# A two-layer attention kernel on one core: task placement over ticks, half ticks of the second attention, part transfers, and the sequence loop written out

**Profiler page.** One profiled execution on the slowest core, in us unless ns is written; L12 is line 12 of the kernel. 1 busy time (PEld: TensorE's weight loads), 2 busy tenths in 40 slices (PEclk: granted clock), 3 DMA queues, 4 the chain that ended last, 5 costly groups with the idle time before them and its releaser, 6 DMA issues. The chain is left out here.

```text
span 3961.3 us, 67447 instructions
## 1 busy us (share of the span) xinstructions
PE 3169.1 (80%) x20864; PEld 1662.4 (42%) x20864; DVE 2004.2 (51%) x5450; ACT 1558.8 (39%) x3241; POOL 1073.6 (27%) x1482
## 2 busy tenths in 40 slices
PE   4877878788787887878878788787878878788767
PEld 2544444444444444444444344443444444444422
DVE  3345455455545554554555555545545555455455
ACT  2433434334343343534434344343443434344344
POOL 1432232323223232232322313222132231323120
PEclk9998889888798888988989889888988989889886
DMA  2010020100101001010010101101010020100120
GB/s 65 18 39 20 10 47 13 42 16 15 41 16 41 13 15 41 16 47 8 20 37 16 47 8 39 24 10 47 8 47 16 10 47 13 44 13 13 41 46 4
DMA packets 102986, 105.81 MB, mean 27 GB/s; under 512 B 35524, under 2 KB 81988, under 8 KB 99404
## 3 DMA queue, kind: packets, MB, share of 16 engines
q1 hardware_dynamic: 102604, 101.07, 10.6%
HBM read 68.77 MB, written 29.88 MB: 25 GB/s over the span
## 5 line engine op out<-in xcount | busy, mean ns | idle before, releaser
L1125 DVE TENSOR_REDUCE mx<-sc 128x1 f32<-128x512 f32 x1024 | 642.4, 679 | 251.7 <-PE sc L1442 250.8
L854 ACT ACTIVATE pt<-sc 128x512 f32<-128x512 f32 (+3 forms) x1024 | 392.2, 435 | 765.9 <-PE sc L1361 764.9
L877 ACT ACTIVATE pt<-sc 128x512 f32<-128x512 f32 x1024 | 555.8, 602 | 340.4 <-PE sc L1435 339.9
L1071 DVE CUSTOM_DVE_ANT_0 junk<-sc,relkey 128x128 bf16<-128x128 f32 (+3 forms) x1024 | 464.3, 487 | 370.0 <-PE sc L1337 236.0
L1442 PE MATMUL sc<-KS,QS 48*128 48x512 bf16 x1024 | 287.1, 433 | 317.7 <-issue 187.1
L703 POOL COPY psums<-pt 128x128 f32<-128x128 f32 x256 | 74.7, 295 | 1331.2 <-ACT pt L854 1331.0
L1276 PE MATMUL pj<-xnT,wqkv 128*128 128x512 f32 x512 | 376.3, 826 | 44.5 <-ACT y L800 37.6
L707 POOL TENSOR_TENSOR psums<-psums,pt 128x256 f32<-128x256 f32 (+1 forms) x512 | 306.8, 622 | 334.8 <-ACT pt L854 334.8
L707 POOL TENSOR_TENSOR psums<-pt 128x384 f32<-128x384 f32 x256 | 252.3, 1007 | 507.8 <-ACT pt L854 506.6
L1435 PE MATMUL sc<-QS,KS 51*128 51x512 bf16 x1024 | 262.7, 415 | 133.7 <-DVE mx L1071 109.6
L1358 PE MATMUL sc<-QH,KH 64*128 64x256 f32 (+2 forms) x1024 | 281.6, 434 | 89.1 <-DVE mx L1071 54.6
(11 more groups left out here) (130 smaller groups left out, 5195.5 us busy)
## 6 DMA issues: line engine op xcount, KB each, us to landing
rbc<-scr_r SPq DMA_DIRECT2D x128, 256.0 KB, 4.0
scr_p<-y SPq DMA_DIRECT2D x320, 64.0 KB
QS<-scr_p SPq DMA_DIRECT2D x32, 384.0 KB, 6.1
KS<-scr_p SPq DMA_DIRECT2D x32, 384.0 KB, 5.5
QM<-mrow SPq DMA_DIRECT2D x512, 2.0 KB
QS<-nrow SPq DMA_DIRECT2D x384, 2.0 KB
x_in<-in_L_attn_x SPq DMA_DIRECT2D x16, 256.0 KB, 2.8
scr_p<-tanh SPq DMA_DIRECT2D x64, 64.0 KB
```

Of the source, the lines that this page charges most:

```text
L854: act.activation(pt[:, base + OFFS[k]:base + OFFS[k] + WIDTH[k]], sc[tile_bank("st0", m)][:, c0:c0 + WIDTH[k]], ACT.Exp, scale=SLOPES[2 * ...
L877: act.activation(pt1[:, GS * (m % 2) + 2 * j + h, :], sc[tile_bank("st1", 2 * n + h)][:, :], ACT.Exp, scale=float(DS) ** -0.25).then_inc(s ...
L1071: dve.tensor_tensor_reduce(out=junk[:, m % 2, 0:width], in0=sc[tile_bank("mx0", m)][:, 0:width], in1=relkey[:, T - width:T], scale=1.0, sc ...
L1125: dve.reduce_max(mx1[:, g % 2, at:at + 1], sc[tile_bank("mx1", 2 * t + h)][:, :], AXIS.X).then_inc(s_mxd1, 1)
```

**Timings so far.**

| what | value |
|---|---|
| median of 3 runs | 3957.96 us (3951.04 to 3959.59) |
| the profiled execution's own time, its span | 3963.12 us, 3961.3 us |
| PE busy | 3169.1 us (80%) |
| DVE, ACT, POOL busy | 2004.2 (51%), 1558.8 (39%), 1073.6 us (27%) |
| mean granted TensorE clock | 0.873 of full speed |
| instructions executed | 67447 |
| instruction queues (q8, q14) | 3.21 MB and 1.52 MB |
| DMA issues `scr_p<-y`, `scr_p<-tanh` | 320 and 64, of 64 KB each |
| DMA issue `KS<-scr_p` | 32, of 384 KB, 5.5 us to landing |

**Task.**

```python
xn = _layernorm(x)
x = x + attn0(xn) + ffn0(xn)      # attn0: 16 heads of 64, causal, rel * slope added, softmax, @ v, @ w_out
xn = _layernorm(x)
x = x + attn1(xn) + ffn1(xn)      # attn1: 16 half heads of 8 after rope, softmax(q k d**-0.25) @ v,
                                  #        o1 - lam * o2, rms norm, @ Wo.T
# ffn: x + 0.5 * (silu(layernorm(x) @ w1 + b1) @ w2 + b2), both weights dequantised from int32
```

**Change tried.** The positions of tasks in ticks are new; transposes, vector steps, GpSimd steps and stores of one task now have ticks of their own. Each tick's steps of the second attention are issued in two halves with other work between. The stores of parts are a task of their own, one transfer a slot in place of two; the small row transfers are merged in the same way. The loop is gone: all bodies are written out.

```diff
-FIRST_LOOPED, LAST_LOOPED = 3, NB - 2
-ROPE_AT = (45, 46)
-STACK_AT = (48, 50)
-VALS_AT, HT1_AT = 50, 51
-L1_AT, L1_TICKS = 52, 28
-TAIL_AT = 80
-OT_AT, OUT_AT = 83, 84
+ROPE_AT = (46, 47)
+STORE_AT = (45, 49)
+STACK_AT = (50, 51)
+VALS_AT = 49
+HT1_AT = 51
+L1_AT = 54
+L1_TICKS = 28
+TAIL_AT = 82
+TURN3_AT = 83
+OT_AT = 86
+OUT_AT = 87
+TURN_ROPE_AT = (47, 48)
...
-KEY_LAG = GU + 5          # 13
-HEADS_AT = GU + 1         # 9
-TURN_AT = GU + 4          # 12
-NORM_LAG = 3
+KEY_LAG = 14
+HEADS_AT = 9
+TURN_AT = 10
+NORM_LAG = 4
...
+    steps = range(L1_STEPS * m // L1_TICKS, L1_STEPS * (m + 1) // L1_TICKS) if m < L1_TICKS else range(0)
+    return steps if part is None else steps[part:part + 1]
...
         def pipeline(engine, body):
-            for b in range(-1, FIRST_LOOPED):
-                body(Seq(b))
-            with engine.Fori(0, LAST_LOOPED - FIRST_LOOPED + 1) as j:
-                body(Seq(FIRST_LOOPED, j))
-            for b in range(LAST_LOOPED + 1, NB + 2):
+            for b in range(-1, NB + 2):
                 body(Seq(b))
...
+            def store_parts(i, w):
+                stack_used = ready(i.upto(64, 0))
+                for c in range(3):
+                    part_there = ready(i.upto(6, 3 * w + c + 1))
+                    if w == 0 and c == 0:
+                        hold(sp, s_stk, stack_used)
+                    sp.wait_ge(s_part, part_there)
+                    for slot in PART_SLOTS[w][c]:
+                        rows = scr_p[w, DS * slot:DS * (slot + 1)]
+                        sp.dma_start(rows.rearrange("d s t -> s d t"), parts[w][c]).then_inc(s_pst[w], 16)
+
             def stack(i, w):
-                for c in range(3):
-                    sp.wait_ge(s_part, i.upto(6, 3 * w + c + 1))
-                    for slot in PART_SLOTS[w][c]:
-                        for h in range(2):
-                            rows = scr_p[w, h, DS * slot:DS * (slot + 1)]
-                            sp.dma_start(rows.rearrange("d s t -> s d t"), parts[w][c][HALF * h:HALF * (h + 1), :]).then_inc(s_pst[w], 16)
-                stored, stack_used = ready(i.upto(32 * SLOTS, 32 * SLOTS)), ready(i.upto(L1N, 0))
+                stored, stack_used = ready(i.upto(16 * SLOTS, 16 * SLOTS)), ready(i.upto(L1N, 0))
                 sp.wait_ge(s_pst[w], stored)
                 hold(sp, s_st1, stack_used)
...
# TensorE, one tick of four (r is the tick's place in a head pair)
-                        if r == 3 and old is not None:
-                            key_scores0(old, p1, 2)
-                        second_attention(b, n)
-                        if old is not None:
-                            key_scores0(old, p1, (None, 0, 1, 3)[r])
+                        second_attention(b, n, 0)
+                        p, i = b.pair(s, 1)
+                        if i is not None:
+                            key_scores0(i, p, 2)
+                        others(b, n)
+                        second_attention(b, n, 1)
+                        p, i = b.pair(s, 0)
+                        if i is not None:
+                            minus_max(i, p)
```

More of the change, by code:

```diff
@@ L95, with l1_chunk @@
 TICKS = 4 * NPAIR
-FIRST_LOOPED, LAST_LOOPED = 3, NB - 2
[L98 to L104, removed]
-ROPE_AT = (45, 46)
-STACK_AT = (48, 50)
-VALS_AT, HT1_AT = 50, 51
-L1_AT, L1_TICKS = 52, 28
-FFN1_AT, FB_AT = 53, 58
-TAIL_AT = 80
-OT_AT, OUT_AT = 83, 84
+X_AT = -20
+LN0_AT = (-18, -14, -12)
+XNT0_AT = -6
+HT0_AT = -2
+FFN0_AT = (4, 5, 8, 9)
+FA_AT = 12
+WOA_AT = 31
+WOB_AT = 43
+LN1_AT = (43, 45, 48)
+XNT1_AT = 46
+ROPE_AT = (46, 47)
[5 more added lines that the diff above has]
+L1_TICKS = 28
+FFN1_AT = (52, 53, 55, 56)
+FB_AT = 60
+TAIL_AT = 82
+TURN3_AT = 83
+OT_AT = 86
+OUT_AT = 87
+HID0_AT = (5, 6, 9, 10)
+HID1_AT = (53, 53, 56, 57)
+ADDA_AT = 13
+ADDB_AT = 61
+ADDWA_AT = 32
+ADDWB_AT = 43
+TURN_ROPE_AT = (47, 48)
+HEAD3A_AT = 83
+HEAD3B_AT = 86
+ADDOUT_AT = 87
+PLN0_AT = (-15, -13)
+PLN1_AT = (44, 46)
+RES0_AT = -11
+RES1_AT = 46
+HEAD3P_AT = 85
+STOREOUT_AT = 91
 NU = NS * NT // 2
 GU = GS * NT // 2
-ROWS_AT = 1
-KEY_LAG = GU + 5
-HEADS_AT = GU + 1
-TURN_AT = GU + 4
-NORM_LAG = 3
+ROWS_AT = 2
+KEY_LAG = 14
+HEADS_AT = 9
+TURN_AT = 10
+SCALE_LAG = 3
+NORM_LAG = 4
+NA_LAG = 0
 L1_STEPS = NU + KEY_LAG
 SCB = 5
-def l1_chunk(n):
+def l1_chunk(n, part=None):
     m = (n - L1_AT) % TICKS
-    return range(L1_STEPS * m // L1_TICKS, L1_STEPS * (m + 1) // L1_TICKS) if m < L1_TICKS else range(0)
+    steps = range(L1_STEPS * m // L1_TICKS, L1_STEPS * (m + 1) // L1_TICKS) if m < L1_TICKS else range(0)
+    return steps if part is None else steps[part:part + 1]
 def l1_ago(n):
@@ L163, in pair_at, with second @@
     return (s - lag) % NPAIR, -((s - lag) // NPAIR)
[L166 to L171, removed]
+MISC = [(XNT0_AT, "xnT0"), (HT0_AT, "hT0"), *((FFN0_AT[f], f"ya{f}") for f in range(NF)), (FA_AT, "fa"), (WOA_AT, "woA"), (WOB_AT, "woB"),
+        (XNT1_AT, "xnT1"), (ROPE_AT[0], "rq"), (ROPE_AT[0], "rqs"), (ROPE_AT[1], "rk"), (ROPE_AT[1], "rks"), (VALS_AT, "vals"), (HT1_AT, "hT1"),
+        *((FFN1_AT[f], f"yb{f}") for f in range(NF)), (FB_AT, "fb"), (TURN3_AT, f"o{NG - 1}"), (OT_AT, "oT"), (OUT_AT, "wo1")]
 def misc_at(n):
-    return [(name, at // TICKS) for at, names in sorted(MISC.items()) if at % TICKS == n for name in names]
+    return [(name, at // TICKS) for at, name in MISC if at % TICKS == n]
 def pj_order():
     order = []
[L182 to L192, removed]
+    def second(n, part):
+        for t in l1_chunk(n, part):
             if (g := l1_rows(t)) is not None:
@@ L196, in pj_order @@
                 order.append(("o", g, l1_ago(n)))
+    for n in range(TICKS):
+        s, r = divmod(n, 4)
+        misc = [(name, "", ago) for name, ago in misc_at(n)]
         if r == 0:
+            order.append(("q", *pair_at(s, -1)))
+            second(n, 0)
             order.append(("k", *pair_at(s, -1)))
-            order.append(("pv", *pair_at(s, 2)))
-        order += [(name, "", ago) for name, ago in misc_at(n)]
+            order += misc
+            second(n, 1)
+        elif r == 1:
+            order.append(("v", *pair_at(s, -1)))
+            second(n, 0)
+            second(n, 1)
+            order += misc
+        elif r == 2:
+            second(n, 0)
+            order.append(("pv", *pair_at(s, 2)))
+            p, ago = pair_at(s, 3)
+            if p % 2 == 0:
+                order.append(("l", p // 2, ago))
+            second(n, 1)
+            order += misc
+        else:
+            second(n, 0)
+            order += misc
+            second(n, 1)
+            order.append(("m", *pair_at(s, 0)))
     return [(f"{name}{idx}", ago) for name, idx, ago in order]
@@ L206, in score_order, with second, tops, keys @@
     order = []
+    def second(n, part):
+        for t in l1_chunk(n, part):
+            if t >= KEY_LAG:
+                order.extend(("st1", l1_ago(n), 2 * (t - KEY_LAG) + h) for h in range(2))
+            if t < NU:
+                order.extend(("mx1", l1_ago(n), 2 * t + h) for h in range(2))
+    def tops(s, lag, q):
+        p, ago = pair_at(s, lag)
+        order.extend(("mx0", ago, 8 * p + 2 * q + j) for j in range(2))
+    def keys(s, lag, k):
+        p, ago = pair_at(s, lag)
+        order.extend(("st0", ago, 8 * p + 2 * k + j) for j in range(2))
     for n in range(TICKS):
         s, r = divmod(n, 4)
[L209 to L225, removed]
+        if r == 0:
+            keys(s, 2, 3)
+            second(n, 0)
+            tops(s, 0, 0)
+            second(n, 1)
+        elif r == 1:
+            tops(s, 0, 1)
+            second(n, 0)
+            keys(s, 1, 0)
+            second(n, 1)
+        elif r == 2:
+            tops(s, 0, 2)
+            second(n, 0)
+            keys(s, 1, 1)
+            second(n, 1)
+            tops(s, 0, 3)
+        else:
+            second(n, 0)
+            keys(s, 1, 2)
+            second(n, 1)
     return order
@@ L567, in max_rows @@
                 sp.wait_ge(s_pje[b], u)
[L568 to L572, removed]
+                for r in range(2):
+                    rows = QM[r:P:HALF, p % 2, :]
+                    sp.dma_start(rows.bitcast(F32).rearrange("o (c f) -> o c f", f=P),
+                                 mrow[0:2 * NT, r, :].bitcast(F32)).then_inc(s_mdma[p % 2], 16)
             def spread_sums(i, g):
@@ L605, in stack @@
                     dst = (QS, KS)[w][HALF * h:HALF * h + STACK, :, :]
-                    sp.dma_start(dst.rearrange("r s t -> r (s t)"), scr_p[w, h].rearrange("r s t -> r (s t)")).then_inc(s_stk, 16)
+                    src = scr_p[w, :, H1 * h:H1 * (h + 1), :]
+                    sp.dma_start(dst.rearrange("r s t -> r (s t)"), src.rearrange("r s t -> r (s t)")).then_inc(s_stk, 16)
             def max1_rows(i, g):
                 sp.wait_ge(s_nt, i.upto(2 * NG, 2 * g + 2))
[L611 to L616, removed]
+                for r in range(3):
+                    rows = QS[STACK + r:P:HALF, 2 * g:2 * g + 2, :]
```

(219 more changed lines are left out.)

279 lines of the change are left out of this document (94 added, 185 removed).

**Outcome.** Run time went down by 15.7%.

The changed kernel takes 3337.28 us (median; 3320.13 to 3348.00) against 3958.78 us before: ratio 0.8429, 95% interval 0.8386 to 0.8472. That is 622 us less. The forecast was 3670 us with a range down to 3560: the direction held, the size did not.

A forecast was written before the change was run, and what follows sets the result against it. TensorE, busy 80% of the span, was taken as the bound. Gains of 187 us (stack wait), 37 (loop) and 35 (clock), 259 in all, gave about 3700 us; 30 net for new orders made 3670, range 3560 to 3780.

The forecast's parts named there:

- The stack wait: First matmul of the second attention, waiting for key parts stored and read back: 16 waits, 187.1 us, all expected gone.
- The two ticks: Second attention starts two ticks later, some 15 us at 243 us a sequence of 32 ticks, more than the gap.
- No cost of the loop in that gap: The wait before the second attention's first matmul is not the loop's, since written-out sequences have it too.
- 37 us at its back edges: First matmul of a body: 37.0 us in 11 waits, one per loop back edge, gone without the loop.
- The clock: Behind a gap the granted clock was 0.78 for 10 us; full clock saves about 2 us a sequence, 35 us in all.
- The new orders: Half ticks spread TensorE's row-maximum waits, 109.6 us at the key scores; 30 us net after a tail three ticks longer.
- The rival: Score matmuls closer behind their readers bring such waits at four places, 440 us, giving about 4110 us; chance of slower 0.04.

**Why the forecast got the direction and missed the size.**

**Outcome.** 622 us went, of which the forecast had named 289. Measured step by step from the kernel before, the loop written out gave 58 us, the early part stores 229, and all other places and orders together 335 us (3672 to 3337). That last term is the largest single one, and the main cause of the outcome. Its main visible part is TensorE waiting less for VectorE's row maxima: all such waits together went from 328 us to 83 us, with idle time down by 189 us and busy time by 129 through a higher clock (both of profiled executions, whose spans lie 318 us apart).

**The stack wait (187 us, expected gone).** Right. The first matmul of the second attention waited in each sequence for the key parts to come back from DRAM. With the stores alone made early and merged, and the second attention still starting at tick 52, the wait fell from 184 to 18 us; in the changed kernel, which starts it two ticks later, it is 4.9. The two ticks, which the forecast set against the gap, were needed for the last 13 us at most; whether the merging was needed is not shown.

**No cost of the loop in that gap; 37 us at its back edges.** Right. With only the loop written out the stack wait stayed at 184.1 us, and the wait of the first matmul of a body went. The kernel gained 58 us, since 20 us of busy time went as well. The forecast had put no price on the clock behind a back edge.

**The clock (35 us).** The mechanism was right, the size too small: the loop (20 us) and the early stores (61 us) together took 3169 - 3088 = 81 us off TensorE's busy time. One window behind one gap showed 0.78, and the forecast took that for the whole cost. The full change took 210 us off. Shorter gaps cost clock too. In the kernel before, TensorE once stood for 1.52 and then for 2.25 us:

```profile
1286.35 0.44 PE L1358 MATMUL sc<-QH,KH 64*128 64x384 f32 x1 [1.52 <-DVE mx L1071]
...
1292.34 1.22 PE L1442 MATMUL sc<-KS,QS 48*128 48x512 bf16 x3 [2.25 <-DVE mx L1071]
```

The clock had been at 1.00 from 1279 to 1291 us and is at 0.50 from 1292 to 1309 us, through two more waits of 1.22 and 0.98 us (stretch, length, busy of PE, PEld, DVE, ACT, POOL, then PEclk):

```profile
1289.00:1294.00 5.00, 2.74 (x25) 1.54 (x23) 5.00 (x11) 1.40 (x4) 2.84 (x3) 0.80 0.38 107
1294.00:1299.00 5.00, 3.78 (x15) 1.83 (x14) 1.97 (x4) 1.85 (x5) 3.31 (x4) 0.50 0.00 0
1299.00:1304.00 5.00, 4.02 (x13) 1.67 (x12) 3.13 (x7) 0.69 (x1) 0.00 (x0) 0.50 0.01 2
1304.00:1309.00 5.00, 5.00 (x14) 1.27 (x15) 1.42 (x6) 0.60 (x1) 0.00 (x0) 0.50 0.00 0
1309.00:1314.00 5.00, 4.39 (x35) 2.95 (x32) 1.93 (x7) 2.35 (x4) 0.00 (x0) 1.00 0.01 3
```

In 1304 to 1309 TensorE is busy throughout at 0.50, which is 1.2 GHz. The Trainium skill's page "TensorE: Matmul & The Clock Gate" (section "A second HAM failure mode: psum-queue depth-cycling") describes such a loss from frequent small idle stretches between groups of matmuls; these rows agree.

**The new orders (30 us net). This is the step that failed.** It measured 335 us. The forecast looked at one row (109.6 us at the key scores) where the same wait stood in eight, 340 us in all. It also counted waits and not the clock behind them: of the 335 us some 129 are busy time. What the parts are worth depends on where they stand. On the old places, half ticks gave 121 us and the FFN vector step a tick later another 94, which together leaves 119 us to the changed kernel. Taken back from the changed kernel, whole ticks cost about 22 us. The vector step back in its own tick (5 us more) and all small tasks back at the tick's end (18 us less) made no difference that stands out of the spread of the runs.

The mechanism behind the 94 us is shown. VectorE stood 274 us in its own order before a step whose input ScalarE had not finished, and in the wait read closely finished score tiles stood behind its last 0.5 us and the 0.69 us of the step. With that step a tick later this wait was gone, and the row-maximum waits of TensorE fell from 280 to 222 us. Of the 222 us left, 136 us were waits of 1 us or more, most of them behind VectorE's rope steps (78 us) and norm steps (47 us); the changed kernel has 34 us of that length and none behind either.

**What stays open.** The last 119 us contain the move of the last block, which costs 56 us (below); so the rest is worth about 3456 - 3281 = 175 us. It, and why the changed kernel hardly needs the halves and lags, lie in what was not undone alone: the new tick numbers (FFN matmuls at ticks 4, 5, 8, 9 and not 0 to 3, the rope matmuls a tick later), the order of the norm steps, the later place of `pv` and the sums, the new lags of the second attention, the new places on GpSimd, and the merged row transfers. The traces say where it shows, not which of these did it.

**The rival (slower through score matmuls closer behind their readers, 4110 us).** It did not happen. One piece of the change does cost time: the last block's score matmuls in the third tick and the next pair's first. With that alone put back, the kernel took 3280.83 us, 56 us less than the changed one; added alone to the old places it cost 47 us, where the projections' wait for the turned row maxima rose from 5.8 to 65.0 us. The rival's mechanism is not what the traces show in either: added, the row-maximum waits fell from 280 to 228 us, and put back, idle time stayed (388 and 396 us) and busy time fell by 77 us with a higher clock, for a reason that is open.

**What to carry to other kernels.**

When engines run fixed orders against shared banks, add up one wait over every line it appears on, and price the clock behind it too; one row and one window were each a fraction of the cost here. Before calling an engine at 51% busy harmless, look at what stands in its order ahead of the step that the others need: VectorE's waits for small steps, and its rope and norm steps, were TensorE's waits for row maxima one step later. The worth of a placement holds only for the other placements around it (half ticks: 121 us on the old places, 22 on the new), so add parts to the old kernel and also take them from the new one.

**What the runs showed of the hardware.**

- An issue of a part store took about 0.6 us on the queue whether it moved 64 KB (ten in 6.17 us) or 128 KB (five in 3.16 us). The Trainium skill's page "DMA: Bandwidth & Descriptors" (section "🎯 Rules for kernel authors") advises merging small transfers, and says that under 64 KB one pays mostly overhead; here merging two of 64 KB into one of 128 KB still halved the issuing time.
- A back edge of the loop cost TensorE 37.0 / 11 = 3.4 us of idle time, and the kernel with the loop took 58 us more than with it written out. The instruction queues moved 3.73 MB with the loop alone written out (2.74 + 0.99) and 4.73 MB with the loop: written out, the program fetched less.
- Waits of 1.52 and 2.25 us, ending at 1286.35 and 1292.34 us, were followed by 1.2 GHz (0.50) until 1309 us, the last 5 us of it with TensorE fully busy.
